# Four buffers instead of three for the high parts of the first layer, with the second layer's weights loaded later

## The diff under test

`SPLIT` goes from 3 to 4. For the room, the seven tiles of weights that only the second layer uses move from "both" to "layer1", over the first layer's tiles. Their loads move from the start (SP's queue and POOL's) to POOL's queue after the last chunk's product of the first layer; `mean_w` and `w_xp_s` are cleared there too. The split of `w_in` and `w_dt` by ACT and DVE moves from the start to the round between the layers, and PE waits for the late weights before the products that use them. The other constants are loaded as before.

```diff
-CONSTS = 7
+CONSTS = 5
-SPLIT = 3
+SPLIT = 4
...
-        mean_w = both("mean_w", [P, P])
-        gcn_w_s = both("gcn_w_s", [P, D])
-        w_in_hi = both("w_in_hi", [P, 2 * DI], F32R)
...
+        mean_w = place("layer1", "mean_w", [P, P])
+        gcn_w_s = place("layer1", "gcn_w_s", [P, D])
+        w_in_hi = place("layer1", "w_in_hi", [P, 2 * DI], F32R)
...
+        w_in_raw = decay[0][:, :, :].rearrange("p h w -> p (h w)")[:, 0:2 * DI]
+        w_dt_raw = decay[1][0:4 * RANK, 0, 0:DI]
+        dt_signed_w = decay[1][0:4 * RANK, 1, 0:DI]
...
-            sp.dma_start(small_raw[0:4 * RANK, 0:DI], w_dt4).then_inc(weights_in, 16)
             sp.dma_start(dt_rule_c[:, :], dt_rule).then_inc(weights_in, 16)
-            sp.dma_start(w_in_raw[:, :], w_in).then_inc(w_in_raw_in, 16)
...
+            def late_weights():
+                nc.gpsimd.memset(mean_w[:, :], 1.0 / D).then_inc(late_consts, 1)
+                nc.gpsimd.memset(w_xp_s[:, :, :], 0.0).then_inc(late_consts, 1)
+                xp = w_xp.rearrange("(h p) n -> p h n", p=P)
+                pool.dma_start(w_in_raw, w_in).then_inc(late_weights_in, 16)
+                pool.dma_start(w_dt_raw, w_dt4).then_inc(late_weights_in, 16)
+                pool.dma_start(gcn_w_s[:, :], gcn_w).then_inc(late_weights_in, 16)
+                pool.dma_start(w_out_s[:, :, :], w_out.rearrange("(h p) d -> p h d", p=P)).then_inc(late_weights_in, 16)
+                pool.wait_ge(late_consts, 2)
+                for k in range(4):
+                    pool.dma_start(w_xp_s[:, :, RANK * k:RANK * (k + 1)], xp[:, :, 0:RANK]).then_inc(late_weights_in, 16)
+                for k in (1, 2, 3):
+                    pool.dma_start(w_xp_s[:, :, 32 * k:32 * k + 2 * NS], xp[:, :, RANK:RANK + 2 * NS]
+                                   ).then_inc(late_weights_in, 16)
...
                     pool.wait_ge(acc_full, NC)
+                    late_weights()
                     nc.gpsimd.memset(pick[:, :, :], 0.0).then_inc(pick_cleared, 1)
...
-            act.wait_ge(w_in_raw_in, 16)
-            nc.scalar.activation(w_in_hi[:, :], w_in_raw[:, :], ACT.Copy).then_inc(weights_hi, 1)
...
                     node_rows(NC - 1)
+                    act.wait_ge(late_weights_in, 16 * 11)
+                    nc.scalar.activation(w_in_hi[:, :], w_in_raw, ACT.Copy).then_inc(weights_hi, 1)
+                    nc.scalar.activation(dt_signed_w, w_dt_raw, ACT.Identity,
+                                         scale=dt_rule_c[:, 3:4]).then_inc(weights_hi, 1)
...
                     dve.wait_ge(x1_stored, (NC + 1) * 16)
+                    dve.wait_ge(weights_hi, 2)
+                    nc.vector.tensor_tensor(w_in_lo[:, :], w_in_raw, w_in_hi[:, :].bitcast(F32),
+                                            ALU.subtract).then_inc(weights_lo, 1)
...
                             if f < 1:
-                                pe.wait_ge(weights1_in, 16 * 17)
+                                pe.wait_ge(late_consts, 2)
+                                pe.wait_ge(late_weights_in, 16 * 11)
...
                             pe.wait_ge(front_dve, dve_at(f, "norm_lo"))
+                            if f == 0:
+                                pe.wait_ge(weights_lo, 2)
...
-            pe.wait_ge(weights_lo, 2)
             rounds(one_round)
```

More of the change, by code:

```diff
@@ L138, in gnn_mamba @@
         item_raw = [agg_w, x1_w]
-        w_in_raw = user_w
         small_raw = userT
@@ L147, in pair @@
             return place("layer1", name, [P, HALF, CW])
+        mean_w = place("layer1", "mean_w", [P, P])
+        gcn_w_s = place("layer1", "gcn_w_s", [P, D])
+        w_in_hi = place("layer1", "w_in_hi", [P, 2 * DI], F32R)
+        w_in_lo = place("layer1", "w_in_lo", [P, 2 * DI], F32R)
+        w_xp_s = place("layer1", "w_xp_s", [P, HALF, P])
+        w_dt_pair = place("layer1", "w_dt_pair", [4 * RANK, DI], F32R)
+        w_out_s = place("layer1", "w_out_s", [P, HALF, D])
         pick = place("layer1", "pick", [P, 2 * NS, P], BF16)
@@ L193, in gnn_mamba @@
         item_rest_ready = sem("item_rest_ready")
-        w_in_raw_in = sem("w_in_raw_in")
+        late_consts = sem("late_consts")
+        late_weights_in = sem("late_weights_in")
         weights_hi = sem("weights_hi")
@@ L240, in gnn_mamba @@
         block = ctx.enter_context(nc.Block())
-        dt_signed_w = x_in[1].rearrange("p r d -> p (r d)")[0:4 * RANK, 0:DI]
         def width(c):
@@ L410, in _ @@
             nc.gpsimd.memset(ones[:, :], 1.0).then_inc(consts, 1)
-            nc.gpsimd.memset(mean_w[:, :], 1.0 / D).then_inc(consts, 1)
             nc.gpsimd.memset(eps_c[:, :], EPS).then_inc(consts, 1)
             nc.gpsimd.memset(state[:, :, :], 0.0).then_inc(consts, 1)
-            nc.gpsimd.memset(w_xp_s[:, :, :], 0.0).then_inc(consts, 1)
-            pool.wait_ge(consts, 6)
+            pool.wait_ge(consts, 4)
             nc.gpsimd.affine_select(out=ident[:, :], in_=ident[:, :], compare_op=ALU.not_equal, fill=1.0, base=0,
@@ L424, in _ @@
                                         ALU.subtract).then_inc(item_split, 1)
[L427 to L440, removed]
-                pool.dma_start(dst, src).then_inc(weights1_in, 16)
+            for dst, src in [(gcn_b_c[:, :], gcn_b.rearrange("(p a) -> p a", a=1)),
+                             (ln_g_c[:, :], ln_g.rearrange("(p a) -> p a", a=1)),
+                             (ln_b_c[:, :], ln_b.rearrange("(p a) -> p a", a=1)),
+                             (conv_w_c[:, :, :], conv_w.rearrange("(h p) k -> p h k", p=P)),
+                             (conv_b_c[:, :], conv_b),
+                             (b_dt_c[:, :], b_dt),
+                             (skip_c[:, :], D_skip),
+                             (A_c[:, :, :], A_log.rearrange("(h p) n -> p h n", p=P))]:
+                pool.dma_start(dst, src).then_inc(weights1_in, 16)
@@ L485, in _ @@
                                  ACT.Copy).then_inc(bias_kept, 1)
-            act.wait_ge(w_in_raw_in, 16)
-            nc.scalar.activation(w_in_hi[:, :], w_in_raw[:, :], ACT.Copy).then_inc(weights_hi, 1)
-            nc.scalar.activation(dt_signed_w, small_raw[0:4 * RANK, 0:DI], ACT.Identity,
-                                 scale=dt_rule_c[:, 3:4]).then_inc(weights_hi, 1)
             def item_part1(k):
@@ L578, in _ @@
             chunks0(chunk0)
-            act.wait_ge(weights1_in, 16 * 17)
+            act.wait_ge(weights1_in, 16 * 8)
             nc.scalar.activation(A_c[:, :, :], A_c[:, :, :], ACT.Exp).then_inc(a_exp, 1)
@@ L719, in _ @@
             dve.wait_ge(bias_kept, 1)
[L721 to L726, removed]
             def item_bias(k):
@@ L896, in one_round @@
                     dve.wait_ge(x1_stored, (NC + 1) * 16)
+                    dve.wait_ge(weights_hi, 2)
+                    nc.vector.tensor_tensor(w_in_lo[:, :], w_in_raw, w_in_hi[:, :].bitcast(F32),
+                                            ALU.subtract).then_inc(weights_lo, 1)
+                    nc.vector.scalar_tensor_tensor(out=w_dt_pair[:, :], in0=w_dt_raw,
+                                                   scalar=dt_rule_c[:, 2:3], in1=dt_signed_w,
+                                                   op0=ALU.mult, op1=ALU.add).then_inc(weights_lo, 1)
                     return
@@ L986, in _ @@
             pe.wait_ge(consts, CONSTS)
-            pe.wait_ge(weights_in, 16 * 6)
+            pe.wait_ge(weights_in, 16 * 5)
             for k in range(2):
```

## The computation

```python
h = relu(layernorm(x))                                   # x: 10000 x 128
x = x + relu(adj @ (item_feat @ W_item.T + b_item) + h @ W_user.T + b_user)
h = relu(layernorm(x))
g = relu(adj @ h @ gcn_w + gcn_b)
n = layernorm(g) * ln_g + ln_b
xc, z = split(n @ w_in)                                  # 256 channels each
u = silu(conv4(xc) + conv_b)
dbc = u @ w_xp                                           # 8 + 16 + 16 columns
dt = softplus(dbc[:, :8] @ w_dt + b_dt)
# scan over the 10000 rows, 16 states a channel:
#   hst = exp(-dt * exp(A_log)) * hst + dt * B * u ;  ys = hst @ C
x = x + ((ys + u * D_skip) * silu(z)) @ w_out
```

## Where the time went without the edit

| | before |
|---|---|
| median of 3 runs | 3118.06 us (3118.02 to 3119.45) |
| the profiled execution's own time | 3118.57 us |
| its span | 3116.6 us |
| PE busy | 2879.1 us (92%) |
| DVE busy | 2745.4 us (88%) |
| ACT busy | 1792.3 us (58%) |
| POOL busy | 810.9 us (26%) |
| last product of the first layer | 1195.4 us from the start |

### One profiled run, no edit

One profiled execution on the slowest core, in us unless ns is written; L12 is line 12 of the kernel. 1 busy time (PEld: TensorE's weight loads), 2 busy tenths in 40 slices (PEclk: granted clock), 3 DMA queues, 4 the chain that ended last, 5 costly groups with the idle time before them and its releaser, 6 DMA issues. The chain is left out here.

```text
span 3116.6 us, 29041 instructions
## 1 busy us (share of the span) xinstructions
PE 2879.1 (92%) x9873; PEld 1720.8 (55%) x9873; DVE 2745.4 (88%) x2605; ACT 1792.3 (58%) x2427; POOL 810.9 (26%) x372
## 2 busy tenths in 40 slices
PE   8999999999999999999999999999999999999742
PEld 7777777777777775444444444444444444444421
DVE  7888878888888872189999999999999999999998
ACT  6788788778788873244444444444444444444542
POOL 4100000000000001034444444444444444443444
PEclk9999999999999999999999999999999999999855
DMA  9999999999999999776666666667667666666400
GB/s 341 355 348 356 362 350 353 361 354 352 357 359 350 354 326 324 269 252 234 224 237 234 231 237 224 232 225 238 234 226 240 226 231 226 237 235 203 120 7 7
DMA packets 207512, 828.31 MB, mean 266 GB/s; under 512 B 19186, under 2 KB 79556, under 8 KB 206852
## 3 DMA queue, kind: packets, MB, share of 16 engines
q1 hardware_dynamic: 206804, 826.10, 75.0%
q0 software_dynamic: 560, 0.35, 0.0%
HBM read 816.14 MB, written 10.24 MB: 265 GB/s over the span
## 5 line engine op out<-in xcount | busy, mean ns | idle before, releaser
L1040 PE MATMUL acc<-adjb,node_h 128*128 128x512 f32 (+1 forms) x3120 | 1378.5, 590 | 0.0
L802 DVE TENSOR_TENSOR adj_lo<-adjb,adj_hi 128x1536 fp32r<-128x1536 f32 (+1 forms) x520 | 890.6, 1728 | 213.7 <-ACT adj_hi L539 213.2
L458 POOL TENSOR_TENSOR ysum<-ysum,weighted 128x1024 f32<-128x1024 f32 (+1 forms) x320 | 741.7, 2318 | 1156.4 <-DVE hist L867 1111.8
L1040 PEld LDWEIGHTS acc<-adjb,node_h 128*128 128x128 f32 x3120 | 598.9, 193 | 650.5 <-issue 625.2
L539 ACT ACTIVATE adj_hi<-adjb 128x1536 fp32r<-128x1536 f32 (+1 forms) x520 | 747.8, 1452 | 217.2 <-PE acc L1033 215.4
L867 DVE TENSOR_TENSOR_SCAN hist<-decay,state,drive 128x512 f32<-128x512 f32 (+1 forms) x640 | 793.1, 1278 | 1.8 <-issue 0.4
L1031 PE MATMUL acc<-adj_hi,item_lo 128*128 128x512 f32 (+1 forms) x1560 | 619.5, 397 | 26.5 <-DVE adj_lo L802 24.4
L597 ACT ACTIVATE decay<-dt,Aneg_c 128x512 f32<-128x512 f32 (+1 forms) x640 | 419.5, 703 | 331.1 <-DVE hist L867 327.7
L1032 PE MATMUL acc<-adj_lo,item_hi 128*128 128x512 f32 (+1 forms) x1560 | 601.5, 386 | 0.0
L1033 PE MATMUL acc<-adj_hi,item_hi 128*128 128x512 f32 (+1 forms) x1560 | 600.4, 385 | 0.0
L882 DVE TENSOR_TENSOR weighted<-hist,c_all 128x1024 f32<-128x1024 f32 (+1 forms) x320 | 378.6, 1183 | 5.7 <-PE c_all L1095 5.6
(11 more groups left out here) (125 smaller groups left out, 1694.3 us busy)
## 6 DMA issues: line engine op xcount, KB each, us to landing
adjb<-in_adj_main SPq DMA_DIRECT2D x988, 768.0 KB, 5.7
adjb<-in_adj_last SPq DMA_DIRECT2D x52, 408.0 KB, 4.1
x_in<-in_x SPq DMA_DIRECT2D x19, 256.0 KB, 6.8
x_dram<-x_s SPq DMA_DIRECT2D x19, 256.0 KB, 6.6
x_in<-x_dram SPq DMA_DIRECT2D x19, 256.0 KB, 4.8
out_rows<-x_in SPq DMA_DIRECT2D x19, 256.0 KB, 5.2
node_h<-in_featT SPq DMA_DIRECT2D x3, 1280.0 KB, 9.7
adjr<-in_adj_rest SPq DMA_DIRECT2D x38, 32.0 KB, 5.8
```

What stands on the lines that cost most here:

```text
L458: nc.gpsimd.tensor_tensor(y, y, weighted[m % 2][:, :, 0:w], ALU.add).then_inc(summed, 1)
L802: nc.vector.tensor_tensor(adj_lo[:, slot, :, 0:w], adjb[:, slot, :, 0:w], adj_hi[:, k % SPLIT, :, 0:w].bitcast(F32), ALU.subtract).then_in ...
L1040: ins = nc.tensor.matmul(acc[par][:, 0:w], node_h[:, cols], adjb[:, slot, j, 0:w], start=(t == 0), stop=False)
```

## On the chip

Change in run time: -1.6%.

| | before | after |
|---|---|---|
| median | 3118.04 us (4 runs) | 3066.99 us (4 runs, 3066.42 to 3067.31) |
| span of the profiled execution | 3116.6 us | 3065.2 us |
| PE busy | 2879.1 us | 2849.3 us |
| last products of the first layer start | 1195.30 us | 1143.84 us |

The ratio is 0.9835, with a 95% interval of 0.9822 to 0.9847: 51 us less. The first layer alone gives it: its end moves from 1195.30 to 1143.84 us, by 51.46 us, and the span falls by 51.4 us.

The account below looks back on a forecast made before the run. PE was taken to bound the first layer, held back by the splitting. From 3118 us, 41 us of returned waits and 1 us at the start were subtracted, giving 3076 us, range 3060 to 3098.

Parts of the forecast that it names:

- PE as the limit, tied back by the splitting: First layer: PE should limit at 2.04 us per group of nine products, but splitting on ACT and DVE holds it back.
- A margin of 0.25 us: First layer, three buffers: splitting ends about 3.8 us after release, against 4.08 us of PE work; some 0.25 us spare.
- Up to 63.5 us can return: First layer: PE's weight loads waited 63.5 us for the low part; a fourth buffer could return all of it.
- A third off, since part of the waits would turn from PE to DMA: First layer: DMA already busy 0.96 and ring still seven, so of 63.5 us only about 41 us return.
- About 1 us at the start: Kernel start: dropping the weight load and split shortens the chain to the first product by about 1 us.
- The late weights cost nothing: Between the layers: weights issued from 1196 us are first needed at 1269.31, 73 us later, so the path loses nothing.
- The clearing of `pick`: After the first layer: it moves back some 10 us and is not needed before 1330.
- The other side: the eleven late loads hold back the second layer, 3128 us: Rival: transfers cannot follow, late loads delay the second layer's first product some 10 us, giving 3128 us; slower given 0.03.

## Looking back

### Why the prediction held, and where its sum was short

The main cause is shown: in the first layer PE was the limit and was kept waiting where extra work on ACT or DVE met a margin of about 0.25 us a group. The fourth buffer of high parts adds one group's 2.04 us to that margin, and PE's weight loads wait 3.4 us for the low part instead of 63.5 us (from 89 us to the end of the layer). The kernel takes 51 us less, 3066.99 instead of 3118.04 us. With three buffers again and all the rest of the change kept it took 3118.83 us beside 3118.53 us of the kernel before, so all of the gain is the buffer's.

- **PE as the limit, tied back by the splitting.** Right. After the change PE is busy in all of the 1019 us from 89 to 1108 us. With three buffers and only ACT's table loads taken out of the first layer (one table with both functions, loaded ahead) the kernel took 3094.45 us: 24 us came back with neither a buffer nor a transfer changed. With four buffers the same edit gave 3066.86 us, nothing more. Bursts on ACT and the depth of the buffers are thus two cures for the same loss, not two gains that add. What caused the other 27 us with three buffers, most likely the row operations on ACT and DVE, was read from a timeline and not tested by a run.

- **A margin of 0.25 us.** The size is right, the working is not. The prediction counted ACT's 0.55 us of idle time as the time from PE's release of a buffer to ACT's start. Those 0.55 us begin where ACT's own last split ended, at 499.86 us. The product that releases the buffer starts only at 499.92 us and lasts 0.39 us, and ACT starts at 500.41, some 0.1 us after its end. The other end of the sum was off by about as much: the weight load that needs the low part runs ahead of the products and starts two groups after the start of the releasing product, not after its end. The two errors nearly cancel, which is luck. Read directly, DVE ends 0.31 us before the weight load, with about 0.05 us of that for handing over.

- **Up to 63.5 us can return.** Too high by a fifth. This was the waiting of the weight loads, which run ahead of the products. Of it 60.1 us went, and 51 us came back, 0.85 us for each. The ratio is nearly the same in the other runs, counted from the changed kernel: 32.0 us more of such waits and 27.5 us more time with three buffers and no table loads, 29.5 and 25.4 us with one ring slot less. At one of the waits, a weight load waited 0.73 us and the products came 0.60 us late.

- **A third off, since part of the waits would turn from PE to DMA.** This step failed: the discount of some 22 us should have been nothing. The wait for DMA did appear, 82.3 us on ACT in 146 pieces of at most 1.4 us, but PE's weight loads waited only 0.8 us for the low part in that stretch. By the program ACT may write up to three groups ahead of the one that PE uses, so a late load used up lead and not PE's time. With the table loads gone as well, ACT's wait for DMA grew to 113.3 us and the time stayed at 3066.86 us. DMA rose from 354 to 371 GB/s when PE asked for more, busy 0.98. The discount belonged to the next smaller ring: with six slots in place of seven the changed kernel took 3092.35 us, 25 us more, ACT waited 164.9 us for DMA and PE's weight loads 26.0 us for the low part. A wait of an engine that is not the limit was priced as if it were PE's.

- **About 1 us at the start.** Not there. The loads of the weights are gone from the front of the queue, but the first small products wait for the last of the small loads, which landed at 8.02 us instead of 7.80, and the first product with a split group starts at 19.51 us instead of 19.28.

- **The late weights cost nothing.** Right. They are issued from 1145.03 to 1152.31 us and split on ACT at 1169.05. The product that first needs them starts 74.0 us after the last products of the first layer start, before (1269.31 against 1195.30) and after (1217.86 against 1143.84). The clearing of `pick` starts 8.5 us after them where it had started 0.8 us after them, and cost nothing either.

- **The other side: the eleven late loads hold back the second layer, 3128 us.** Did not happen, by the same two pairs of numbers.

The sum was 41 + 1 = 42 us; measured were 51 + 0. The prediction took 12 us too much for the waits and then 22 us too much off, so the total missed by only 9 us: part of its closeness is luck. The range of 3060 to 3098 us held the result.

### What to carry to other kernels

Where a chain of engines has to finish one buffer in nearly the time in which the limiting engine uses the others, an average idle share says nothing: here ACT and DVE each had a fifth of their time free and PE still lost 51 us, in waits of 0.65 us on average. Those behind table loads were worth 24 us of it. Work out the margin from one turn in the timeline, from the end of the last helper's work to the start of the weight load that needs it, compare it with the longest burst, and then choose the cheaper cure, one more buffer or a shorter burst, since they do not add. Charge a new wait on a helper engine only when the engine's lead does not cover it, and test the lead by taking a buffer away.

### What the runs showed of the hardware beyond that

DVE operations with two inputs in SBUF took up to 14 times as long beside a select on POOL. In the kernel after, the clearing of `pick` lies over the row work of the last chunk. From its timeline:

```profile
1155.99 7.80 POOL L477 TENSOR_SCALAR_AFFINE_SELECT pick<-pick 128x4096 bf16<-128x4096 bf16 x2
1158.25 0.61 DVE L772 TENSOR_TENSOR x_s<-misc,bias_b 128x256 f32<-128x256 f32 x2 [15.84 <-PE misc L1072]
1158.89 5.03 DVE L780 SCALAR_TENSOR_TENSOR x_s<-x_s,x_in 128x256 f32<-128x256 f32 x2
...
1163.93 3.83 POOL L477 TENSOR_SCALAR_AFFINE_SELECT pick<-pick 128x4096 bf16<-128x4096 bf16 x1
1164.73 0.30 DVE L753 BATCH_NORM_AGGREGATE moments<-stats 128x2 f32<-128x6 f32 x3
...
1165.90 1.94 DVE L758 SCALAR_TENSOR_TENSOR nmr<-moments,rstd 128x2 f32<-128x2 f32 x2 [0.87 <-ACT rstd L514]
```

The second of the pair that starts at 1158.89, on 16 rows and 128 columns, is the slow one:

```profile
1160.02 3.91 DVE L780 SCALAR_TENSOR_TENSOR x_s<-x_s,x_in 16x128 f32<-16x128 f32 x1
```

It takes 3.91 us here, and 0.27 us in the kernel before, where the selects had ended. The pair on two columns takes 1.94 us here, its longer one 1.87 us, where the kernel before has 0.14 and 0.16 us after the selects had ended. The two slow pairs end at 1163.92 and 1167.84 us, 0.13 and 0.08 us after the end of a select (1163.79 and 1167.76). The kernel before shows it once too: there the first of the pair, on 128 rows and 256 columns, started at 1210.34, beside its last select, and took 1.45 us, against 0.69 us for twice as many columns elsewhere. The operations at 1158.25, which read one input from PSUM, took 0.61 us for 256 and 128 columns, where one on 512 columns takes 0.68 us elsewhere, and the aggregation at 1164.73, with one input, took the same 0.30 us beside a select as it had after them. The Trainium skill (GPSIMD Engine Reference, Specifications) says that this engine's SBUF interfaces are shared with VectorE and contend with instructions with two SBUF inputs. The trace agrees: the operations with both inputs in SBUF were slowed, 3.91 us instead of 0.27 us, and the other two kinds were not. Here the delay lasted to the end of the select. It cost nothing, since PE did not wait for these rows; no run separates it.
